# A macaron layer: another first feed-forward block, another static order of the instructions, and no fillers ahead of the loop

## The diff under test

- The down weights are loaded after half of the gate and up weights instead of after all of them, with a semaphore of their own.
- The six butterfly instructions over the down weights go from GpSimd to VectorE, one after each of the first six `up` steps. The four folds write four different banks and no longer wait for each other's eviction; a down matmul waits for the quarter of the weights that it reads.
- The layer norms take Ln and Exp on ScalarE in place of Sqrt on ScalarE and a reciprocal on VectorE.
- `low` (two small projections and their evictions) moves from ahead of the first projections of the keys to behind two of them; `beta` moves forward.
- Clearing four tiles moves to GpSimd; banks 3 and 4 are cleared behind the folds.
- All 123 `warm` calls between the first block and the loop are gone. Ahead of the first norm 15 instead of 18 are made. The loop gets one per turn, and the tail 53 instead of 30.
- The four engines' lists in the prologue, the loop and the tail hold the same calls in another order.

```diff
-WARM_START, WARM_TURN, WARM_HAD, WARM_NORM = 18, 6, 3, 12
+WARM_START, WARM_TURN, WARM_HAD, WARM_NORM = 15, 6, 3, 12
...
             for i in range(4):
                 e.dma_start(f.wu[:, 2 * i:2 * i + 2], wu[:, 2 * i:2 * i + 2]).then_inc(f.d_wu[i], 16)
+                if f.first and i == 1:
+
+                    e.dma_start(wdh[:, :, :], wd).then_inc(f.d_wd, 16)
...
             def fold(m):
 
-                w.wait_ge(f.g_fly, 6)
-                if m >= 2:
-                    w.wait_ge(f.v_fold, m - 1)
-                mm(bank[6 + m % 2][:, :], had, f.wdt[:, 2 * m:2 * m + 2, :].rearrange("p a d -> p (a d)")).then_inc(f.p_fold, 1)
+                w.wait_ge(f.v_fly, 6)
+                mm(bank[FOLD_BANKS[m]][:, :], had, f.wdt[:, 2 * m:2 * m + 2, :].rearrange("p a d -> p (a d)")).then_inc(f.p_fold, 1)
...
             def down(k):
-                w.wait_ge(f.v_hh, k + 1)
-                w.wait_ge(ffn1.v_fold, 4)
+                w.wait_ge(f.v_hh, max(k + 1, 6))
+                w.wait_ge(f.v_fold, k // 2 + 1)
...
             for k in range(8):
                 up(k)
+                if k < 6:
+                    fly(k // 2, k % 2)
...
-            w.wait_ge(f.d_wd, 32)
-            for i, (src, dst) in enumerate(((wdh, f.wdt), (f.wdt, wdh), (wdh, f.wdt))):
-                w.wait_ge(f.g_fly, 2 * i)
...
             net = second_tensor(w, e, ffn2)
-            w.wait_ge(ffn1.a_low, 2)
+            w.wait_ge(ffn1.a_xT, 4)
 
             project_k(0, 0)
             project_k(0, 1)
-            warm(7)
-            warm(7)
...
+            low()
             project_k(0, 2)
...
             for p in range(2, NS):
                 rhs(p - 3, 0, 3)
+                solve(p - 3, 0, 3)
                 update(p - 3, 1, 2)
-                solve(p - 3, 0, 3)
+                update(p - 3, 0, 3)
                 turn(p - 2, 3)
-                update(p - 3, 0, 3)
+                rhs(p - 3, 1, 3)
                 project_k(p, 2)
```

More of the change, by code:

```diff
@@ L163, in ffn_tiles @@
                 f.bt = sb("bt", [P, 8, 2, NS * R])
-            f.d_x, f.d_wd, f.d_low, f.d_out = (sem(f"d_{n}{tag}") for n in ("x", "wd", "low", "out"))
+            f.d_x, f.d_wd, f.d_wsb, f.d_low, f.d_out = (sem(f"d_{n}{tag}") for n in ("x", "wd", "wsb", "low", "out"))
             f.d_wu = [sem(f"d_wu{tag}{i}") for i in range(4)]
@@ L330, in normal @@
                 ins.then_inc(f.s_ln, 1)
-                w.wait_ge(f.s_ln, 4 * count + 1)
+                w.wait_ge(f.s_ln, 3 * count + 1)
                 for j in range(2):
@@ L358, in up, with fly @@
                                        in1=f.gs[:, k % 2, :], op0=MUL, op1=MUL).then_inc(f.v_hh, 1)
+            def fly(i, half):
+                src, dst = ((wdh, f.wdt), (f.wdt, wdh), (wdh, f.wdt))[i]
+                w.wait_ge(f.d_wd, 16)
+                w.wait_ge(f.v_fly, 2 * i)
+                s4 = src[:, :, :].rearrange("p (m two b) d -> p m two (b d)", two=2, b=1 << i)
+                d4 = dst[:, :, :].rearrange("p (m two b) d -> p m two (b d)", two=2, b=1 << i)
+                e.tensor_tensor(d4[:, :, half], s4[:, :, 0], s4[:, :, 1], (ADD, SUB)[half]).then_inc(f.v_fly, 1)
             def folded(m):
-                w.wait_ge(f.d_wd, 32)
+                w.wait_ge(f.d_wsb, 16)
                 w.wait_ge(f.p_fold, m + 1)
-                e.scalar_tensor_tensor(out=wdh[:, 2 * m:2 * m + 2, :], in0=bank[6 + m % 2][:, :].rearrange("p (a d) -> p a d", a=2),
+                e.scalar_tensor_tensor(out=wdh[:, 2 * m:2 * m + 2, :], in0=bank[FOLD_BANKS[m]][:, :].rearrange("p (a d) -> p a d", a=2),
                                        scalar=1.0 / 64, in1=f.wsb[:, :].unsqueeze(1).broadcast_to([P, 2, D]),
@@ L376, in ffn_vector @@
                 up(k)
+                if k < 6:
+                    fly(k // 2, k % 2)
             for m in range(4):
                 folded(m)
+            for b in (3, 4):
+                w.wait_ge(f.v_fold, b)
+                e.memset(bank[b][:, :], 0.0).then_inc(s_zero, 1)
             for j in range(2):
@@ L384, in ffn_gpsimd @@
         def ffn_gpsimd(w, e, f):
-            w.wait_ge(f.d_wd, 32)
-            for i, (src, dst) in enumerate(((wdh, f.wdt), (f.wdt, wdh), (wdh, f.wdt))):
-                w.wait_ge(f.g_fly, 2 * i)
[L389 to L392, removed]
+            w.wait_ge(f.p_turn, 1)
+            for blank in (Ztf[:, :, :], Pd[:, :, :, :], At[:, :, :, 0:8], Zc[:, :, :]):
+                e.memset(blank, 0.0).then_inc(g_zero, 1)
             w.wait_ge(f.a_xT, 4)
@@ L789, in decay, with low @@
                 ins.then_inc(p_decay, 1)
+            def low():
+                w.wait_ge(ffn1.d_low, 16)
+                w.wait_ge(ffn1.a_xT, 4)
+                for i in range(2):
+                    for hf in range(2):
+                        ins = mm(bank[5][:, T * i:T * i + T], ffn1.wl[:, hf, P * i:P * i + P], xT2[:, hf, :], hf == 0, hf == 1)
+                ins.then_inc(ffn1.p_low, 1)
             def beta():
                 w.wait_ge(ffn1.g_xe, 8)
-                w.wait_ge(ffn1.v_hh, 8)
+                w.wait_ge(ffn1.v_fold, 4)
                 for t in range(8):
@@ L1197, in delta_tensor @@
                 products(p - 1, 2, 0)
+                first(p - 2, 0)
                 products(p - 1, 2, 1)
                 products(p - 1, 2, 2)
-                first(p - 2, 0)
                 second(p - 2, 0)
@@ L1277, in delta_tensor @@
             solve(last - 2, 1, 7)
+            turn_v(last - 1, 0)
             update(last - 2, 0, 7)
@@ L1280, in delta_tensor @@
             mean_square(last - 2)
-            turn_v(last - 1, 0)
             products(last, 1, 0)
@@ L1284, in delta_tensor @@
             products(last, 1, 2)
+            gate(last)
             products(last, 1, 3)
-            gate(last)
             products(last, 1, 4)
@@ L1291, in delta_tensor @@
             products(last, 2, 0)
+            first(last - 1, 0)
             products(last, 2, 1)
             products(last, 2, 2)
-            first(last - 1, 0)
+            second(last - 1, 0)
+            products(last, 2, 3)
+            products(last, 2, 4)
+            third(last - 1, 0)
             turn_v(last - 1, 1)
-            second(last - 1, 0)
+            fourth(last - 1, 0)
             turn_v(last - 1, 2)
             turn_v(last - 1, 3)
-            third(last - 1, 0)
-            products(last, 2, 3)
-            products(last, 2, 4)
-            fourth(last - 1, 0)
-            turn(last, 0)
-            first(last - 1, 1)
             products(last, 3, 0)
             products(last, 3, 1)
+            turn(last, 0)
             products(last, 3, 2)
@@ L1309, in delta_tensor @@
             products(last, 3, 4)
+            first(last - 1, 1)
+            solve(last - 1, 0, 0)
+            turn_v(last, 0)
+            second(last - 1, 1)
+            warm(2)
             turn(last, 1)
-            solve(last - 1, 0, 0)
-            second(last - 1, 1)
+            warm(2)
+            warm(2)
             update(last - 1, 0, 0)
             third(last - 1, 1)
+            warm(2)
             rhs(last - 1, 0, 1)
@@ L1361, in delta_tensor @@
             warm(2)
+            update(last - 1, 1, 0)
+            warm(2)
+            update(last - 1, 0, 1)
+            rhs(last - 1, 1, 1)
+            turn_v(last, 1)
+            warm(2)
+            warm(2)
+            warm(2)
+            turn_v(last, 2)
+            rhs(last - 1, 0, 2)
+            solve(last - 1, 1, 1)
+            solve(last - 1, 0, 2)
+            update(last - 1, 1, 1)
+            update(last - 1, 0, 2)
+            warm(2)
+            rhs(last - 1, 1, 2)
+            rhs(last - 1, 0, 3)
+            warm(2)
+            warm(2)
+            warm(2)
+            turn(last, 3)
+            solve(last - 1, 1, 2)
+            solve(last - 1, 0, 3)
+            update(last - 1, 1, 2)
+            warm(2)
+            warm(2)
+            warm(2)
+            warm(2)
+            rhs(last - 1, 1, 3)
+            update(last - 1, 0, 3)
+            rhs(last - 1, 0, 4)
+            solve(last - 1, 1, 3)
+            warm(2)
+            solve(last - 1, 0, 4)
+            update(last - 1, 1, 3)
+            update(last - 1, 0, 4)
+            rhs(last - 1, 1, 4)
+            rhs(last - 1, 0, 5)
+            warm(2)
+            warm(2)
+            warm(2)
+            solve(last - 1, 1, 4)
+            warm(2)
+            turn_v(last, 3)
+            solve(last - 1, 0, 5)
+            warm(2)
+            warm(2)
+            update(last - 1, 1, 4)
+            update(last - 1, 0, 5)
+            warm(2)
+            rhs(last - 1, 1, 5)
+            warm(2)
             warm(2)
@@ L1967, in delta_scalar @@
             place(last - 1, 3)
+            tap_v(last, 2)
+            tap_v(last, 3)
             first(last - 1, 0)
+            silu_v(last, 1)
+            second(last - 1, 0)
+            third(last - 1, 0)
+            silu_v(last, 2)
             turned_v(last - 1, 1)
```

(120 more changed lines are left out.)

849 lines of the change are left out of this document (326 added, 523 removed), and 5 rows, old and new, of the table last.

## What the kernel has to compute

```python
x = x + 0.5 * ffn(layernorm(x))      # first feed-forward block
x = x + attn(layernorm(x))           # gated delta rule with 4 keys per token
x = x + 0.5 * ffn(layernorm(x))      # second feed-forward block

def ffn(x):                          # HIDDEN = 256, INTER = 1024, SCALE = 64
    x = fwht(x * SU_ug) / SCALE
    up = x @ W_up.T * (Wscale_ug[:INTER] * SCALE)
    gate = x @ W_gate.T * (Wscale_ug[INTER:] * SCALE)
    x = fwht(silu(gate) * up * SU_dp) / SCALE
    return x @ W_down.T * (Wscale_dp * SCALE)

def attn(x):
    q, k, v = (silu(causal_conv4(x @ W.T)) for W in (Wq, Wk, Wv))
    q, k = l2norm(q), l2norm(k)
    log_alpha = -exp(A_log) * softplus(x @ Wf1.T @ Wf2.T + dt_bias)
    beta = sigmoid(x @ Wb.T)
    o = delta_rule(q, k, v, log_alpha, beta)      # per chunk: a triangular solve, then the state's update
    gate = sigmoid((x @ Wg1.T + bg1) @ Wg2.T + bg2)
    return (o * rsqrt(mean(o * o) + eps) * onorm_w * gate) @ Wo.T
```

## Where the time went without the edit

| what | before |
|---|---|
| time, median of 3 runs (lowest to highest) | 739.57 us (739.54 to 742.22) |
| the profiled execution's own time / span of its slowest core | 743.9 us / 742.1 us |
| spans of the 8 cores | 728.3 to 742.1 us |
| granted TensorE clock, mean per core | 0.903 to 0.916 |
| busy share PE / DVE / ACT / POOL | 89% / 73% / 62% / 52% |
| share of PE in the chain that ended last | 68% |

### Its profile

One profiled execution on the slowest core, in us unless ns is written; L12 is line 12 of the kernel. 1 busy time (PEld: TensorE's weight loads), 2 busy tenths in 40 slices (PEclk: granted clock), 3 DMA queues, 4 the chain that ended last, 5 costly groups with the idle time before them and its releaser, 6 DMA issues.

```text
span 742.1 us, 21188 instructions; the slowest of 8 cores (728.3 to 742.1 us)
## 1 busy us (share of the span) xinstructions
PE 662.3 (89%) x8772; PEld 562.9 (76%) x8772; DVE 542.5 (73%) x1228; ACT 460.3 (62%) x979; POOL 383.1 (52%) x680
## 2 busy tenths in 40 slices
PE   8789999558998899889988999899889988899997
PEld 7568888447787788678867886788678867888896
DVE  4227899598799899959986898699964676673443
ACT  2217885677768876857686677676864255537253
POOL 0720144883788578637864686578644844300000
PEclk9999999898999999969997999799975886659999
DMA  7602032003002200310031003100110003000000
GB/s 229 204 1 61 20 82 64 1 18 127 3 2 83 77 1 3 121 40 1 3 98 62 2 2 93 66 2 3 33 49 1 2 16 115 2 1 2 2 1 15
DMA packets 9344, 31.67 MB, mean 43 GB/s; under 512 B 800, under 2 KB 3616, under 8 KB 9120
## 3 DMA queue, kind: packets, MB, share of 16 engines
q1 hardware_dynamic: 9248, 30.32, 13.1%
HBM read 30.05 MB, written 0.26 MB: 41 GB/s over the span
## 4 chain that ended last, share of the span: by engine, by line
PE 68%; ACT 16%; DVE 7%; issue 5%; POOL 2%; DMA 2%; SPq 1%; DVEq 0%; ACTq 0%; POOLq 0%
PE bank L740 57%; ACT acc L1497 3%; DVE acc L2096 3%; ACT Ztf L1497 3%; PE bank L830 3%; PE bank L618 3%; PE bank L821 3%; PE bank L207 2%; DMA wsb<-in_wsd 2%; ACT Us L1497 1%; DVE Rs L2096 1%; ACT sg L1498 1%; ACT rn L1498 1%; ACT o L1498 1%; POOL wdt L391 1%
## 5 line engine op out<-in xcount | busy, mean ns | idle before, releaser
L2096 DVE SCALAR_TENSOR_TENSOR acc<-bank,vc,acc 128x255 f32<-128x255 f32 (+2 forms) x432 | 175.6, 472 | 18.4 <-ACT acc L1497 18.3
L2863 POOL TENSOR_TENSOR LZ<-LZ,LT 128x120 f32<-128x120 f32 (+26 forms) x217 | 103.8, 478 | 17.0
L2093 DVE TENSOR_TENSOR X<-KQ,Fl 128x640 f32<-128x640 f32 x128 | 108.1, 883 | 6.0 <-PE bank L740 4.2
L2860 POOL TENSOR_TENSOR LT<-LA,LZ 128x120 f32<-128x120 f32 (+26 forms) x217 | 93.6, 432 | 19.9 <-issue 4.1
L1497 ACT ACTIVATE Us<-bank 128x128 f32<-128x128 f32 x128 | 33.8, 278 | 90.8 <-PE bank L740 90.6
L740 PE MATMUL bank<-X 128*32 128x20 f32 (+3 forms) x4096 | 79.4, 212 | 11.0 <-issue 7.5
L740 PEld LDWEIGHTS bank<-X 128*32 128x32 f32 x4096 | 67.8, 116 | 25.5 <-issue 17.0
L740 PE MATMUL bank<-xT,WK 128*128 128x256 f32 x320 | 82.2, 404 | 4.7 <-DVE acc L2096 3.9
L2803 POOL TENSOR_TENSOR kdec<-KQ,Fe 128x256 f32<-128x256 f32 x64 | 45.8, 738 | 77.3 <-PE bank L830 77.2
L1497 ACT ACTIVATE acc<-bank,vc 128x256 f32<-128x256 f32 x144 | 60.3, 471 | 32.1 <-PE bank L740 31.4
L740 PEld LDWEIGHTS bank<-xT,WK 128*128 128x128 f32 x320 | 61.7, 201 | 17.7 <-DVE acc L2096 7.3
(11 more groups left out here) (206 smaller groups left out, 1440.0 us busy)
## 6 DMA issues: line engine op xcount, KB each, us to landing
WK<-in_wkq SPq DMA_DIRECT2D x8, 1408.0 KB, 8.3
WV<-in_wv SPq DMA_DIRECT2D x8, 1152.0 KB, 6.5
wu<-in_wu SPq DMA_DIRECT2D x8, 512.0 KB, 7.4
WO<-in_wo SPq DMA_DIRECT2D x8, 256.0 KB, 4.2
wdh<-in_wd SPq DMA_DIRECT2D x1, 1024.0 KB, 13.0
cs<-in_cst SPq DMA_DIRECT2D x1, 472.0 KB, 14.6
wl<-in_wlow SPq DMA_DIRECT2D x1, 320.0 KB, 14.2
vc<-in_vec SPq DMA_DIRECT2D x1, 312.5 KB, 19.6
```

The lines of the kernel that those rows point to most:

```text
L2093: return e.tensor_tensor(o, a, b, op)
L2096: return e.scalar_tensor_tensor(out=o, in0=a, scalar=sc, in1=b, op0=op0, op1=op1)
L2860: e.tensor_tensor(tmp, LA[:, j + 1:32, 8 * (j % R) + j // R].unsqueeze(2).broadcast_to([P, rr, cc]), LZ[:, j, 0:cc].unsqueeze(1).broadcast ...
L2863: e.tensor_tensor(LZ[:, j + 1:32, 0:cc], LZ[:, j + 1:32, 0:cc], tmp, SUB).then_inc(g_row, 1)
```

## On the chip

The kernel now needs 6.0% less time.

| | before | after |
|---|---|---|
| time, median (lowest to highest) | 739.92 us (739.54 to 742.22) | 696.51 us (693.17 to 698.93) |
| ratio | | 0.940 (95% interval 0.935 to 0.945) |
| profiled execution: own time / span of its slowest core | 743.9 / 742.1 us | 693.2 / 691.4 us |
| spans of the 8 cores | 728.3 to 742.1 us | 670.0 to 691.4 us |

In the profiled execution of after the four cores of one die were granted 0.81 of the clock for most of the time from 45 to 204 us, so where a single core is read behind the first block it is core 3, the slowest of the other die.

The account below looks back on a forecast made before the run. The prediction took VectorE to bound the prologue without fillers and TensorE's busy time to limit the loop. From 739.6 us it took 10 (first block), 8 (prologue) and 1 (loop and tail): about 721 us, range 705 to 736.

Parts of the forecast that it names:

- First block: First feed-forward block: VectorE butterflies behind up steps save 7.5 us, moving two small projections some 2.5 us; together 10 us.
- Prologue: 53 to 187 us: without 123 fillers (31.3 us of TensorE) VectorE bounds it; at most some 20 us, 8 us counted.
- Loop and tail: Loop, TensorE busy 413 of 453 us: reordering wins only part of the other 40 us; 1 us counted, tail included.
- their 23 more: Tail: 23 more fillers, included in the 1 us gain counted for loop and tail together.
- The way to the other side: Prologue without fillers at half clock, loop losing 3 us in each of six turns: about 745 us; chance of slower 0.05.

## Afterwards

### Why the prediction missed: right on the first block, wrong on loop and tail

The main cause of the measured 43 us is the new order of the loop: its turns are some 2 us shorter at the full clock, and TensorE's granted clock falls less often in them. In the profiled executions the last five of its six turns went from 359.2 to 335.3 us (median of the cores). With the old order put back alone they took 360.5 us; with the new order alone put into the old kernel they took 344.4 us, and that kernel was 22 us faster than before on the same chip (734.9 against 757.0 us). Beside it stand the first block, 14 us; the stretch behind the loop, 13 us; and the prologue, 5 us. These are medians over cores and sum to about 55 us, near the 54 by which the median span fell (734.0 to 679.9 us). The slowest cores of these two executions differ by 51 us, as the cores of the new kernel lie further apart (670 to 691 us). The medians over all runs differ by 43: the profiled run of before, 743.9 us, lay 4 above its median and that of after, 693.2 us, 3 below.

**First block: right in kind, 10 us forecast, 13.6 measured.** The step said that butterflies on VectorE behind the up steps take them off the path (7.5 us) and that moving two small projections gives 2.5 us. Both came out: 7.9 and 2.9 us. The folds began at 25.31 us, while the last gate steps still ran, the down matmuls at 28.75, the sum at 35.42 instead of 46.17; from there to the first projection it is 4.7 us instead of 7.6. A butterfly of 128x1024 took 1.22 us on VectorE, against 2.35 us on GpSimd and my 1.4. The missing term is 2.8 us: TensorE's fillers at the very start wait for a small clearing instead of a large one (1.05 instead of 3.06 us) and are 30 matmuls instead of 36, so that the first transposes behind them start at 7.18 instead of 9.99 us.

**Prologue: the size was near, the reason wrong.** I counted 8 us because the fillers' 31 us of TensorE would go. The stretch became 5 us shorter as the median (97.3 to 92.1), 7 on a core that was never granted 0.81 (97.3 to 90.3 us, core 3 of both). But the old kernel with nothing but the fillers taken out needed 101.9 to 102.8 us on such cores, 5 us more than with them. The gain is that of the new lists. On cores at 0.81 the four combinations give the same picture: old lists with fillers 103.7 us, old lists without 105.7 to 107.5, new lists without 92.5 to 96.6, new lists with the fillers put back 115.2 in the median. So the size was near by luck. I had also drawn the stretch too wide, to 187 us; the loop begins before 151.7 us.

**Loop and tail: this step failed.** It said that TensorE's busy time is fixed and that the same work in another order can win only part of the idle time, 1 us for loop and tail together. They won 24 us in the last five turns and 13 behind them. But a busy microsecond at half the clock holds less work. Two turns of one core of before, the second cut at the changes of the clock, show it (core 7; length, busy us with instructions of PE, PEld, DVE, ACT, POOL, then the mean granted clock, DMA share, GB/s):

```profile
193.40:260.80 67.40, 61.91 (x1009) 52.21 (x1008) 61.70 (x137) 51.98 (x114) 50.66 (x92) 1.00 0.13 45
260.80:311.00 50.20, 45.42 (x662) 38.35 (x660) 46.62 (x107) 36.43 (x79) 40.96 (x80) 1.00 0.16 52
311.00:321.00 10.00, 10.00 (x86) 8.12 (x80) 6.41 (x14) 6.29 (x13) 2.05 (x4) 0.50 0.10 39
321.00:333.50 12.50, 11.19 (x272) 9.52 (x270) 9.27 (x17) 9.52 (x22) 7.10 (x10) 1.00 0.01 3
```

The same turn of after, twice (core 1):

```profile
239.40:305.00 65.60, 61.49 (x1013) 52.22 (x1011) 61.51 (x137) 52.20 (x115) 50.00 (x91) 1.00 0.16 46
305.00:370.80 65.80, 61.43 (x1012) 52.18 (x1011) 61.45 (x137) 52.15 (x115) 49.99 (x91) 1.00 0.17 46
```

The first turn of before took 67.4 us. The second did the same work in 72.7, 5.3 more, with 10 us of it at half the clock and TensorE busy in all of them. At the full clock a turn of the old order takes 67.4 us and one of the new 65.6, so some 2 us a turn or 10 in the five are order alone, and VectorE, busy for 61.5 us, leaves little more. The rest of the gain is the clock: of the 40 turns of before (five on each of eight cores) 32 held time at half of it, most of them 10 us or more; of the 40 of after 17 did, most of them 3 to 5 us. Per core the five turns had 45 us at half the clock before and 11 after (14 in another profile of the same kernel). At the price of that second turn, half a microsecond for one at half the clock, the 31 to 34 us less make 16 to 18 us. This estimate of 26 to 28 us is a little over the 24 measured. That the lists of the loop, and not the missing fillers ahead, bring most of it was shown by the exchange of the loops; the one filler per turn went with the lists and was not tested alone. With the new order and the 123 fillers ahead the five turns were 9 us longer in two runs; with the old order two runs disagree (7 us shorter without fillers, 1 us longer), so what fillers ahead do to later turns is open.

Why the new order keeps the clock is not shown, but the traces give a hint. Just ahead of the drop at 311 us no wait of TensorE was over 1.3 us, and it was busy for 4.68 of 6 us; at the same place of the new turn it was busy for 5.35 of 6, and the clock stayed (core 7 of before, core 1 of after):

```profile
305.00:311.00 6.00, 4.68 (x185) 3.87 (x184) 5.02 (x12) 4.43 (x9) 3.39 (x5) 0.98 0.47 137
284.00:290.00 6.00, 5.35 (x218) 4.47 (x217) 6.00 (x14) 4.90 (x12) 3.59 (x6) 1.00 0.54 150
```

Under the heading "What's actually happening" the page "TensorE: Matmul & The Clock Gate" of the Trainium skill says that a gate passes half of the pulses or all, by how busy TensorE has lately been. The two levels (1.2 and 2.4 GHz there, 0.50 and 1.00 in these rows) agree, and the two rows above suit the rule; which density of work decides was not measured here. The records also hold a third level, 0.81, up to 205 us.

**Tail: the fillers hold the clock, and I had counted their 23 more as about nothing.** The stretch behind the turns went from 180.4 us (69 at half clock) to 167.7 (24). With the new kernel's lists but all 53 fillers taken out it took 179.5 us (77), so neither the new order nor ScalarE's six table loads less shorten it by more than 1 us by themselves. With the old lists and their 30 fillers behind the new loop it took 181.1 us (69). Whether the fillers' number or their places matter was not separated, and how many of the 13 us the 23 more are worth was not measured.

**The way to the other side** was that the clock falls in the prologue without fillers and takes the gain. It did fall: the four cores of the new kernel that were never granted 0.81 had 17 to 24 us at half the clock in the prologue, where the cores of before had 7 to 10. The gain stayed; TensorE has slack in that stretch (62.8 us busy of 90.4). The other four cores had in addition some 110 to 120 us at 0.81 between the first projection and the first rhs of pair 0, and passed that rhs at 177 to 179 us, 4 us behind the others at 173 to 174. That level is not shown to come from the missing fillers: in the old kernel with all its fillers and the new loop all eight cores had it. So the mechanism was there, at a few us and not at 20.

### What to carry to other kernels

Read TensorE's busy time together with its granted clock before calling it a floor: over 90% busy at a mean clock of 0.92 or 0.81 is not full, and another order of nearly the same instructions gave part of the difference back. Read the value of the clock too, and not only that it is below 1: 10 us at 0.50 and 10 us at 0.81 are not the same loss. Fillers are worth what the stretch makes of them: behind the loop 53 of them gained 14 us; ahead of it 123 of them gained 5 us in the old lists and cost 20 us in the new ones. Exchange one stretch at a time between two kernels, in both directions, and compare by marks inside the trace: the time of the slowest core alone would have hidden which stretch moved.

### What was not expected of the hardware

- On the two other chips four to eight cores were granted 0.81 of the clock for most of the time from about 18 to about 180 us (two cores from 45 to 205), in kernels with fillers and without, and although TensorE was busy for 41.3 of the first 43.6 us; on the first chip four cores of one execution had it from 45 to 204 us. No core of any profile had it behind 206 us, though TensorE was as busy there. What brings and ends it is open.
- It cost 4 us in the first block (43.2 to 44.3 against 40.0 to 40.2 us, cores of one execution) and 3 to 5 us in the prologue without fillers, but 6 to 7 us in the old prologue with its fillers, where TensorE is busier (103.7 against 96.7 to 98.0 us).
- The same kernel took 739.9, 757.0 and 746.8 us on three chips. The mean granted clock of its cores was 0.903 to 0.916 in a profile on the first, 0.862 to 0.898 on the second and 0.866 to 0.934 on the third, so at least part of the difference goes with the clock.
